# One PSUM ring for the decay factors, one SBUF buffer for the products with B, in a selective-scan layer on eight cores

## What was changed

All factors exp(A dt) now go through one ring of four PSUM banks, `da`, in the order of the steps; the three SBUF tiles and the three-bank ring are gone. All four products with B of a group lie side by side in one SBUF buffer `u` of two groups. VectorE makes its own two (in a full window) or its one (in a warm window) in a single instruction, and it does so for the next group, after the second scan of the present one. The copies of B into PSUM by ScalarE and TensorE move one group earlier to fit. The hunks left out rename banks: `u_vec` becomes `da[3]` where the front and the feed-forward part borrow it.

```diff
@@ -40,7 +40,7 @@
 RING = 8
 P_GROUPS = 2
 U_RING = 2
-DA_VEC, DA_POOL = 3, 3
+DA = 4


 class Window:
@@ -59,15 +59,9 @@
 LAST = WINDOWS[-1]


-def by_pool(w, s):
-
-    return s % 4 >= (1 if w.warm else 2)
-
-
-POOL_SEQ = [(w.at, s) for w in WINDOWS for s in range(STEPS) if by_pool(w, s)]
-VEC_SEQ = [(w.at, s) for w in WINDOWS for s in range(STEPS) if not by_pool(w, s)]
-POOL_K = {x: k for k, x in enumerate(POOL_SEQ)}
-VEC_K = {x: k for k, x in enumerate(VEC_SEQ)}
+def by_vec(w, g):
+
+    return 1 if w.warm else 2


 def table(*entries):
@@ -307,8 +301,7 @@
         dt_s = dt_flat[:, :, 0:4 * T].rearrange("p b (c t) -> p b c t", c=4)
         to_end_s = dt_flat[:, :, :].rearrange("p b (c t) -> p b c t", c=4)
         dtx_s = sb("dtx_s", [P, 2, 4, T])
-        da_vec = sb("da_vec", [P, DA_VEC, T])
-        u_pool = sb("u_pool", [P, 3 * U_RING, T])
+        u = sb("u", [P, 4 * U_RING, T])
         h = sb("h", [P, RING, T])
         p = sb("p", [P, 4 * P_GROUPS, T])
         p_flat = p[:, :, :].rearrange("p a t -> p (a t)")
@@ -325,8 +318,7 @@
                   xi[:, :, :].rearrange("p k t -> p (k t)")[:, 0:T // P * DM].rearrange("p (t m) -> p t m", m=DM)]

         b_ps = bank("b_ps")
-        u_vec = bank("u_vec")
-        da_pool = [bank(f"da_pool{k}") for k in range(DA_POOL)]
+        da = [bank(f"da{k}") for k in range(DA)]
         y = bank("y")
         fb = bank("fb")
         mb = bank("mb")
...
@@ -749,9 +741,7 @@
                     return
                 if g == 0:
                     act.wait_ge(s_b, 16 * (w.at + 1))
-                done = VEC_K[(w.at, 4 * g)]
-                if done:
-                    act.wait_ge(s_u_vec, done)
+                act.wait_ge(s_u_vec, GROUPS * w.at + g)
                 nc.scalar.copy(b_ps[:, :], b_rows[:, w.buf, g % 4, :]).then_inc(s_b_act, 1)

             def expert(x, name):
@@ -824,21 +814,15 @@
                             keep(w, g)
                         elif g < 0 and last and not last.warm and goes_on(last):
                             keep(last, GROUPS - 1)
-                    if w.at == WARM and s == 0:
-                        b_to_psum(w, 0)
-
-                    if by_pool(w, s):
-                        k = POOL_K[(w.at, s)]
-                        out, old = da_pool[k % DA_POOL][:, :], POOL_SEQ[k - DA_POOL] if k >= DA_POOL else None
-                    else:
-                        k = VEC_K[(w.at, s)]
-                        out, old = da_vec[:, k % DA_VEC, :], VEC_SEQ[k - DA_VEC] if k >= DA_VEC else None
-                    if old:
-                        act.wait_ge(s_scan, scanned(WINDOWS[old[0]], old[1]))
+                    freed = scanned(w, s) - DA
+                    if freed > 0:
+                        act.wait_ge(s_scan, freed)
                     src = to_end_s[:, i % 2, s % 4, 1:T + 1] if w.warm else dt_s[:, i % 2, s % 4, :]
-                    nc.scalar.activation(out, src, ACT.Exp, scale=a_neg[:, w.dir, s:s + 1]).then_inc(s_exp, 1)
-                    if s % 4 == 2 and not (w.at == WARM and s < 4):
-                        b_to_psum(w, s // 4)
+                    nc.scalar.activation(da[s % DA][:, :], src, ACT.Exp, scale=a_neg[:, w.dir, s:s + 1]).then_inc(s_exp, 1)
+                    if s % 4 == 2 and s // 4 + 1 < GROUPS:
+                        b_to_psum(w, s // 4 + 1)
+                    elif s == STEPS - 2 and n:
+                        b_to_psum(n, 0)
                     decay_factor(w, s)
                     proj = PROJ_ACT_LAST if w is LAST else PROJ_ACT
                     if s in proj and last and not last.warm:
@@ -905,8 +889,8 @@
             def times_b(w, g):

                 i, q = divmod(g, 4)
-                many = 3 if w.warm else 2
-                at = 3 * (g % U_RING)
+                own = by_vec(w, g)
+                at = 4 * (g % U_RING)
                 if q == 0:
                     pool.wait_ge(s_dtx_s[i % 2], spread_loads(w, i))
                 if g == 0:
@@ -914,8 +898,8 @@
                 old, freed = (w, g - U_RING) if g >= U_RING else (following(w, -1), GROUPS + g - U_RING)
                 if old and old.at < w.at or g >= U_RING:
                     pool.wait_ge(s_scan, scanned(old, 4 * freed + 3))
-                nc.gpsimd.tensor_tensor(u_pool[:, at:at + many, :], dtx_s[:, i % 2, 4 - many:4, :],
-                                        b_rows[:, w.buf, q:q + 1, :].broadcast_to([P, many, T]), ALU.mult).then_inc(s_u, 1)
+                nc.gpsimd.tensor_tensor(u[:, at + own:at + 4, :], dtx_s[:, i % 2, own:4, :],
+                                        b_rows[:, w.buf, q:q + 1, :].broadcast_to([P, 4 - own, T]), ALU.mult).then_inc(s_u, 1)

             def times_c(w, g):

@@ -1165,39 +1149,35 @@
                     op = nc.vector.tensor_tensor(v, v, dn[:, :], ALU.add)
                 op.then_inc(x.m_dve, 1)

-            def times_b(w, s):
-
-                i = s // NST
-                if s % NST == 0:
+            def times_b(w, g):
+
+                i, q = divmod(g, 4)
+                if q == 0:
                     dve.wait_ge(s_dtx_s[i % 2], spread_loads(w, i))
+                if w.warm:
+                    dve.wait_ge(s_b_pe, GROUPS * w.at + g + 1)
+                else:
+                    dve.wait_ge(s_b_act, groups_of(w, g))
+                freed = scanned(w, 4 * (g - U_RING) + 3)
+                if freed > 0:
+                    dve.wait_ge(s_scan, freed)
+                own, at = by_vec(w, g), 4 * (g % U_RING)
+                rows_b = b_bank(w, 4 * g)[:, :].unsqueeze(1).broadcast_to([P, own, T])
+                nc.vector.tensor_tensor(u[:, at:at + own, :], rows_b, dtx_s[:, i % 2, 0:own, :],
+                                        ALU.mult).then_inc(s_u_vec, 1)
+
+            def scan(w, s):
+                g = s // 4
+                dve.wait_ge(s_exp, scanned(w, s))
                 if s % 4 == 0:
-                    if w.warm:
-                        dve.wait_ge(s_b_pe, GROUPS * w.at + s // 4 + 1)
-                    else:
-                        dve.wait_ge(s_b_act, groups_of(w, s // 4))
-                k = VEC_K[(w.at, s)]
-                if k:
-                    old = VEC_SEQ[k - 1]
-                    dve.wait_ge(s_scan, scanned(WINDOWS[old[0]], old[1]))
-                nc.vector.tensor_tensor(u_vec[:, :], b_bank(w, s)[:, :], dtx_s[:, i % 2, s % 4, :],
-                                        ALU.mult).then_inc(s_u_vec, 1)
-
-            def scan(w, s):
-                dve.wait_ge(s_exp, scanned(w, s))
-                if by_pool(w, s):
-                    g, many = s // 4, 3 if w.warm else 2
-                    if s % 4 == 4 - many:
-                        dve.wait_ge(s_u, GROUPS * w.at + g + 1)
-                    da = da_pool[POOL_K[(w.at, s)] % DA_POOL][:, :]
-                    u = u_pool[:, 3 * (g % U_RING) + s % 4 - (4 - many), :]
-                else:
-                    k = VEC_K[(w.at, s)]
-                    dve.wait_ge(s_u_vec, k + 1)
-                    da, u = da_vec[:, k % DA_VEC, :], u_vec[:, :]
+                    dve.wait_ge(s_u_vec, GROUPS * w.at + g + 1)
+                elif s % 4 == by_vec(w, g):
+                    dve.wait_ge(s_u, GROUPS * w.at + g + 1)
+                da_s, u_s = da[s % DA][:, :], u[:, 4 * (g % U_RING) + s % 4, :]
                 if w.warm:

                     to = gained[:, s:s + 1] if w.at == WARM - 1 else state[:, 1, s:s + 1]
-                    nc.vector.scalar_tensor_tensor(h[:, s % JUNK, :], da, 1.0, u, ALU.mult, ALU.mult,
+                    nc.vector.scalar_tensor_tensor(h[:, s % JUNK, :], da_s, 1.0, u_s, ALU.mult, ALU.mult,
                                                    accum_out=to).then_inc(s_scan, 1)
                     return
                 if w.at == WARM and s == JUNK:
@@ -1209,7 +1189,7 @@
                     if used > 0:
                         dve.wait_ge(s_mul, used)
                         dve.wait_ge(s_keep, kept_before(w, s // 4))
-                nc.vector.tensor_tensor_scan(h[:, s % RING, :], da, u, state[:, w.dir, s:s + 1],
+                nc.vector.tensor_tensor_scan(h[:, s % RING, :], da_s, u_s, state[:, w.dir, s:s + 1],
                                              ALU.mult, ALU.add).then_inc(s_scan, 1)

             def times_c_last(s):
@@ -1228,9 +1208,12 @@
                     nc.vector.tensor_tensor(state[:, 1, :], decay[:, :], gained[:, :], ALU.add).then_inc(s_joined, 1)
                     dve.wait_ge(s_joined, 1)
                 for s in range(STEPS):
-                    if not by_pool(w, s):
-                        times_b(w, s)
                     scan(w, s)
+                    if s % 4 == 1:
+                        if s // 4 + 1 < GROUPS:
+                            times_b(w, s // 4 + 1)
+                        elif n:
+                            times_b(n, 0)
                     if w is LAST and s >= STEPS - 4:
                         times_c_last(s)
```

(67 more changed lines are left out.)

## The program it belongs to

```python
def selective_scan(xc, dt, Bm, Cm, A, Dp):
    def step(h, ins):
        x_t, dt_t, B_t, C_t = ins
        dA = jnp.exp(dt_t[..., None] * A)
        h = dA * h + (dt_t * x_t)[..., None] * B_t[:, None, :]
        y = jnp.einsum('bdn,bn->bd', h, C_t)
        return (h, y)
    ...
    return ys.swapaxes(0, 1) + xc * Dp

# for the forward and the reversed sequence: in_W, conv of 4 taps, silu,
# dt = softplus(...), Bm, Cm from xproj_W, then
y = selective_scan(xc, dt, Bm, Cm, A, Dp) * jax.nn.silu(z)
# out_W, joined projection, layernorm, then a feed-forward part:
# shared expert + top-2 of 8 experts, layernorm
```

## The kernel as it stood

| what | value |
|---|---|
| time, median of 3 runs | 836.76 us (834.73 to 839.29) |
| profiled execution, span of the slowest core | 831.3 us (all cores 824.1 to 831.3) |
| VectorE busy | 688.6 us, 83% |
| TensorE busy (matmul) | 602.5 us, 72% |
| GpSimd busy | 558.3 us, 67% |
| ScalarE busy | 481.6 us, 58% |
| the 256 scans of VectorE | 320.7 us |
| the 144 products with B on VectorE | 99.2 us |
| mean granted TensorE clock, die 0 and die 1 | 0.829 and 0.826 |

### Profiler output for the unedited kernel

How to read it: one execution, slowest core, us unless ns; L and a number is a source line. 1 busy time by engine, 2 the same in 40 slices (tenths; PEclk the granted TensorE clock), 3 DMA queues, 4 the chain that set the end, 5 groups by cost and what they waited for, 6 DMA issues and landing times. The chain is left out here.

```text
span 831.3 us, 6730 instructions; the slowest of 8 cores (824.1 to 831.3 us)
## 1 busy us (share of the span) xinstructions
PE 602.5 (72%) x1796; PEld 264.9 (32%) x1796; DVE 688.6 (83%) x965; ACT 481.6 (58%) x849; POOL 558.3 (67%) x220
## 2 busy tenths in 40 slices
PE   6897888995936685688766598676356458696994
PEld 2242333432301221133221133121023234263884
DVE  1478986788898899898999898999899998895446
ACT  3359758885775654766664667664553346630353
POOL 0038658666699977899977799977896547781000
PEclk9798999996967688798789699698568588586998
DMA  4249649334503316222414122414232002000000
GB/s 121 94 152 270 207 146 304 136 144 183 215 0 127 142 44 213 97 114 102 158 49 165 49 114 101 155 52 153 86 115 101 0 1 101 0 1 1 13 14 25
DMA packets 23132, 88.67 MB, mean 107 GB/s; under 512 B 3291, under 2 KB 4837, under 8 KB 15542
## 3 DMA queue, kind: packets, MB, share of 16 engines
q1 hardware_dynamic: 23094, 88.24, 30.5%
HBM read 74.20 MB, written 14.03 MB: 106 GB/s over the span
## 5 line engine op out<-in xcount | busy, mean ns | idle before, releaser
L930 POOL TENSOR_TENSOR p<-h,c_rows 128x2048 f32<-128x2048 f32 x63 | 285.6, 4534 | 93.4 <-DVE h L1212 91.6
L917 POOL TENSOR_TENSOR u_pool<-dtx_s,b_rows 128x1024 f32<-128x1024 f32 (+1 forms) x96 | 266.5, 2779 | 49.1 <-DVE h L1200 45.3
L1212 DVE TENSOR_TENSOR_SCAN h<-da_vec,state,u_vec 128x512 f32<-128x512 f32 x128 | 163.8, 1280 | 13.2 <-ACT da_vec L839 0.9
L839 ACT ACTIVATE da_pool<-dt_s,a_neg 128x512 f32<-128x512 f32 x224 | 151.1, 685 | 24.6 <-DVE h L1200 23.5
L1212 DVE TENSOR_TENSOR_SCAN h<-da_pool,state,u_pool 128x512 f32<-128x512 f32 x128 | 156.9, 1261 | 5.8 <-ACT da_pool L839 5.8
L839 ACT ACTIVATE da_vec<-dt_s,a_neg 128x512 f32<-128x512 f32 x160 | 113.8, 716 | 17.9 <-DVE h L1212 17.4
L1182 DVE TENSOR_TENSOR u_vec<-b_ps,dtx_s 128x512 f32<-128x512 f32 x144 | 99.2, 689 | 21.4 <-ACT b_ps L755 13.4
L1487 PE MATMUL y<-p,fold 128*32 128x512 f32 x504 | 78.3, 700 | 37.4 <-POOL p L930 37.4
L1354 PE MATMUL fb<-x_t,fw 128*128 128x512 f32 x128 | 67.2, 650 | 12.0 <-DMA fw<-in_fw 7.3
L1200 DVE SCALAR_TENSOR_TENSOR h<-da_pool,u_pool 128x512 f32<-128x512 f32 x96 | 61.9, 684 | 13.3 <-ACT da_pool L839 9.6
L743 ACT COPY state<-h 128x4 f32<-128x4 f32 x62 | 12.1, 195 | 97.8 <-DVE h L1212 97.7
(11 more groups left out here) (293 smaller groups left out, 937.2 us busy)
## 6 DMA issues: line engine op xcount, KB each, us to landing
dtx_s<-dtx_d SPq DMA_DIRECT2D x24, 1024.0 KB, 8.4
dt_s<-dt_d SPq DMA_DIRECT2D x16, 1024.0 KB, 5.5
dt_s<-to_end_d SPq DMA_DIRECT2D x8, 1026.0 KB, 8.1
b_rows<-bc SPq DMA_DIRECT2D x6, 1024.0 KB, 5.7
dtx_d<-dt_and_rows SPq DMA_DIRECT2D x24, 256.0 KB, 2.9
dt_d<-dt_and_rows SPq DMA_DIRECT2D x16, 256.0 KB, 2.2
c_rows<-bc SPq DMA_DIRECT2D x16, 256.0 KB, 4.0
x_t<-in_x_t SPq DMA_DIRECT2D x6, 512.0 KB, 4.7
```

The lines of the kernel that those rows point to most:

```text
L839: nc.scalar.activation(out, src, ACT.Exp, scale=a_neg[:, w.dir, s:s + 1]).then_inc(s_exp, 1)
L917: nc.gpsimd.tensor_tensor(u_pool[:, at:at + many, :], dtx_s[:, i % 2, 4 - many:4, :], b_rows[:, w.buf, q:q + 1, :].broadcast_to([P, many, ...
L930: nc.gpsimd.tensor_tensor(p[:, to:to + 4, :], h[:, at:at + 4, :], c_rows[:, q:q + 1, :].broadcast_to([P, 4, T]), ALU.mult).then_inc(s_mul, 1)
L1212: nc.vector.tensor_tensor_scan(h[:, s % RING, :], da, u, state[:, w.dir, s:s + 1], ALU.mult, ALU.add).then_inc(s_scan, 1)
```

## Expected

VectorE was taken to set the pace in the full windows on the whole, GpSimd in some stretches. 25 us plus 3 us, less a third and 3 us for ScalarE, left about 16 us: 821 us, range 811 to 833.

## On the chip

Slower: a run takes 1.4% more time than it did.

The changed kernel takes 846.65 us (median; 844.45 to 853.04) against 838.02 us for the kernel before in the same comparison. The ratio is 1.0141 with a 95% interval of 1.009 to 1.0192: it is slower by 1.4%, where 821 us had been forecast. The spans of its eight cores are 833.3 to 845.8 us, against 824.1 to 831.3 before. The ratios compare only executions in which no die ran at a lower clock, while the medians are over all of them: the 838.02 us would be 836.76 us without the one of 862.21 us, and the kernel before with ScalarE held to four steps ahead has only one such execution, which stands for it.

What follows compares the result with a forecast made beforehand.

Steps and rivals of the forecast that it cites:

- The size of what is removed: VectorE's groups: 0.39 us saved per full-window group, 25 us over 64 groups, plus 3 us in the warm windows.
- the double product: Full windows, VectorE: two products of 688 ns become one instruction of 1,228 ns, 0.15 us less per group.
- the scans' operands: Full windows, VectorE: the two scans from SBUF factors go from 1,280 to 1,261 ns, 0.04 us per group.
- each pause between a product and its own scan: Full windows, VectorE: a pause of 0.1 us goes twice per group, 0.2 us.
- What of it counts: Whole kernel: of 28 us, a third goes to waiting for GpSimd and 3 us to ScalarE, leaving about 16 us.
- a third off for stretches in which GpSimd is full: About a third of the full windows: VectorE's gain turns into waiting for GpSimd, a third off the 28 us.
- 3 us for ScalarE: ScalarE only four steps ahead: its long silu and table-load stretches reach VectorE sooner, 3 us taken off the gain.
- The rival that was named: Eight silu passes: shorter ring costs VectorE about 3 us each, GpSimd swallows the rest, about 843 us; slower by over 0.5%: 0.08.
- The warm windows: 32 groups of the warm windows: 0.1 us saved per group, 3 us more gain.

## Looking back

### Why the prediction was wrong

The main cause is that VectorE instructions working inside SBUF wait for GpSimd, and the change moved VectorE into worse moments of it. In the changed kernel one TENSOR_SCALAR of the softplus, (e + 1) - 1 over 512 columns, took 10.05 us after step 159 (9.9 to 10.1 us on seven of the eight cores), where others of its kind take 0.4 us and the same one took 1.18 us before. With this softplus term moved one step earlier in each window and nothing else, the changed kernel took 832.4 us and not 846.7, and was level with the kernel before (ratio 0.998, 0.994 to 1.002), at nearly the same granted TensorE clock (0.818 and 0.821). In another run, with all products back at their scans, seven cores had such a softplus term of 10.4 us and spans of 828.5 to 835.9 us, and the one whose softplus term got through in 1.4 us had 815.9 us.

- **The size of what is removed: about right, in part by luck.** The prediction took 1,228 ns for the double product, 0.04 us for the scans' operands and 0.1 us for each pause between a product and its own scan, 28 us in all. The double product takes 1,198 ns. The estimate took 540 ns for what 512 columns cost without their fixed part, and that was the mean of nine softplus terms of the kernel before, five of 0.40 us and four of 0.60 to 0.83 us; the second 512 columns of the double product cost 510 ns (1,198 - 688), so the two are near by luck. Products and their idle time fell by 21.7 us and the scans by 2.3. The pauses before scans went too, but waits for ScalarE and GpSimd came in their place: the idle time before the steps is 40.4 us against 38.6.
- **What of it counts: the step that failed.** The prediction took a third off for stretches in which GpSimd is full, 3 us for ScalarE, and held everything else on VectorE constant. It was not constant. Between the first and the last step the instructions inside SBUF grew by 33.5 us: softplus terms by 14.5, dt times x by 11.6 and the small tiles and last products with C by 7.4. The trace of the kernel before had the sign of it, the 512-column multiplication dt times x at 3.16 us where the product with an input from PSUM took 0.69, but the prediction has no term for it:

```profile
L1037 DVE TENSOR_TENSOR dt_and_rows<-xc,dt_and_rows 128x512 f32<-128x512 f32 x11 | 34.7, 3158 | 0.0
```

  It is a rendezvous: in all 96 cases between the steps of the full windows it ends 0.55 us after the GpSimd instruction in flight. Work taken out between GpSimd's start and the start of dt times x comes back as a longer dt times x.
- **Where the product went.** Before, one product of a group ran inside that wait, between GpSimd's start and dt times x. The early double product comes after it. With all products back at their scans dt times x fell from 3.88 to 2.98 us and the time from 846.7 to 839.3 us. But the second did not come from the first: over the steps from 160 to 320, where these multiplications lie, they took 10.8 us less, VectorE waited 8.2 us longer, and the stretch shrank by 0.9 us only. What the longer dt times x costs at the end is not shown.
- **The held softplus term.** The prediction saw that GpSimd is full in a third of the full windows (20.00 of 20 us) and expected VectorE to wait there at the buffers. It does, 9.0 us in all. But a VectorE that is faster than GpSimd also reaches its softplus term while the multiplication with C of the group before still runs, and with more GpSimd work released behind it. Eleven of the 96 softplus terms of the full windows began there in the changed kernel, and none in the kernel before. In the kernel before the fourth scan at this place ended 1.5 us after that multiplication, and the softplus term met only a product with B and took 1.18 us. The Trainium skill, in "SBUF — State Buffer", section "Who interferes with whom", says that VectorE's second port pair is GpSimd's only one, that a tensor_scalar in a two-port mode or a VectorE instruction with two SBUF inputs contends for it, and that the later one blocks until the other has finished. The traces agree for dt times x (0.55 us after the GpSimd instruction in flight), and in the changed kernel for the softplus terms of 2.5 us or less (0.28 us after it). By that sentence the softplus term of 10.05 us should have ended with the first GpSimd instruction, about 1.0 us after it began (0.7 us to the end of that one, and the 0.28 us by which these terms end later); it waited out four, and with the term moved one step earlier ten of 24 took 3.85 to 4.5 us and waited out two. The measurement decides.
- **The rival that was named.** For the other side the prediction gave a ring of four that starves VectorE, 843 us. The time was near by luck, for the mechanism was another: moving a softplus term repaired it with the ring at four. A four-step limit is no trifle in itself. Put into the kernel before, it cost 15 us (848.6 against 833.5, one execution), 10.6 of them in waits for the copy of B that ScalarE makes between factors (22.7 us against 12.1 on one core), and the change had moved that copy out of the way (0.8 us). The waits for factors did grow in the changed kernel, from 19.4 to 27.1 us on the slowest cores; how much of that reaches the end is open.
- **The warm windows.** Taking 3 us of gain there was wrong too: step 144 starts 4.6 us later. The early product for a new tile waits in VectorE's program order for the load of `dtx_s` (10.7 us against 1.2), while scans behind it could run. With the late product in the warm windows step 144 starts at 246.9 and not 253.1 us. At the end, with the softplus term repaired as well, this could not be told from nothing: 834.3 us, ratio 1.000, against 832.4 us without it.

Why the kernel is level, and not 16 us faster, once the softplus term is moved, is counted and not shown by a run: dt times x (59.0 us) and the small tiles of the feed-forward part (42.8 us) are as long as in the changed kernel, 18.7 us over the kernel before, and the softplus terms are still 11.3 us over it, 30 us against the 24 us of products and scans. With the overlap of records counted once, VectorE is busy for 629.9 us between the first and the last step, against 623.0 before, and idle for 67.9 us against 75.2. No run had the moved softplus term and the late products of the full windows together.

### What to carry to other kernels

Before pricing a saving on VectorE, mark the instructions in its stream that take both inputs from SBUF, or scale inside SBUF, while GpSimd works: in these traces their length is set by where GpSimd stands, and work taken out just ahead of them comes back as waiting. Look for them by comparing one shape from PSUM and from SBUF in the groups, and check the longest single one (min, median, max), as a median of 0.4 us hid one of 10. Place such instructions where GpSimd can't yet have its next work, keep at least one scan operand in PSUM, and put a product that may wait for a load behind, and not ahead of, the scans that don't need it (here that brought step 144 forward by 6.2 us, with no gain shown at the end).

### What the runs showed that was not expected

- A VectorE instruction inside SBUF can be passed over by GpSimd several times in a row. In the changed kernel 9 of 24 first softplus terms (three windows, eight cores) took 9.3 to 10.1 us and ended only when GpSimd ran out of released work; all nine began while a multiplication with C was in flight, with the next three GpSimd instructions following without a gap. Two others, the first and the second term of one window on one core, began in the same way and got in after the first instruction (0.99 and 1.20 us), so where it stands sets the risk and not the outcome; what decides between them is open.
- With both inputs in SBUF beside a busy GpSimd a 512-column scan took 2,730 ns in the mean (of one core's 86) and up to 5.6 us, against 1,260 ns with one input in PSUM; while GpSimd did nothing the same scan took 1,248 to 1,284 ns.
- GpSimd pays too, less: beside those scans its 1024-column product took 2,821 ns, against 2,461 ns in the full windows of the changed kernel.
